# Attention with two input buffers: row maxima split half a quad ahead, value products issued two steps at a time

## What was changed

- Units are now split into `AHEAD` (query blocks 0 and 1 and the first three query tiles of block 2: 69 units) and `BEHIND` (the rest: 71). The units `BEHIND` of quad G run in steps 0 to 19 of quad G itself, the units `AHEAD` of quad G+1 in steps 20 to 39 of quad G. The stage ahead of the first quad (now "ramp") has the 69 units `AHEAD` of quad 0 alone; the last quad has its own 71 units `BEHIND`.
- Queries, keys and values have two buffers instead of three; quad G+1 (instead of G+2) is loaded at the start of quad G.
- `probs` has four buffers instead of two. Value products are issued at even steps, those of steps s-2 and s-1 one after the other.
- The accumulated output is copied by ScalarE after the first half of the exponentials of the step `kt == 1` (before: after those of `kt == 0`); its transposition comes one step later.

```diff
-BUFS = 3
+BUFS = 2
+PROBS = 4
...
-MAX_FROM, MAX_TO = 1, 39
 SLOTS = 4
+AHEAD = [u for u in range(NU) if UNITS[u][0] < 2 or (UNITS[u][0] == 2 and UNITS[u][1] < 3)]
+BEHIND = [u for u in range(NU) if u not in AHEAD]
+HALF = 20
+TURN_AFTER, Y_AFTER = 6, 4
...
+def spread_units(at, ahead, units, begin, until):
+
+    cost = [UNITS[u][2][1] * UNITS[u][4] + 70 + (1000 if closes(u) else 0) for u in units]
+    room = [(GT - max(0, kt * P - qb * GT)) + 200 if begin <= s < until else 0
+            for s, (qb, kt) in enumerate(STEPS) for _ in range(SLOTS)]
+    place, used, passed_room = 0, 0, room[0]
+    for u, c in zip(units, cost):
+        while (used + c / 2) * sum(room) > passed_room * sum(cost):
+            place += 1
+            passed_room += room[place]
+        at.append((place, (ahead, u)))
+        used += c
...
+    at = []
+    spread_units(at, 0, BEHIND, 0, HALF)
     if kind != "last":
...
+        spread_units(at, 1, AHEAD, HALF, NS)
...
+    for place, (ahead, u) in at:
+        events[place].append(("unit", (ahead, u)))
+        if closes(u):
+            wanted.append((place + TURN_AFTER, ("max", (ahead, UNITS[u][0]))))
...
-        probs = sb("probs", [P, 2, QUAD, GT])
+        probs = sb("probs", [P, PROBS, QUAD, GT])
...
-                need(sp, sT_mm, NP * G)
+                wait_apart(sp, sT_mm, NP * G, passed)
                 for j in range(2):
-                    sp.wait_ge(qk_in[j], 192 * (G + 2))
-                load_quad(sp, kept, qs_dram, ks_dram, G + 2, (G + 2) % BUFS)
+                    wait_apart(sp, qk_in[j], 192 * (G + 1 if kind == "middle" else 1), passed)
+                ahead = G + 1 if kind == "middle" else 1
+                load_quad(sp, kept, qs_dram, ks_dram, ahead, (place + 1) % BUFS if kind == "middle" else 1)
...
-                        elif k == 2 and (s or kind != "first"):
+                        elif k == 2 and s % 2 == 0 and (s or kind != "first"):
+                            values(pe, G, buf, s - 2)
                             values(pe, G, buf, s - 1)
...
-                if s == 0 and kind != "first":
-                    take_o(act, G - 1, NG - 1)
-                if s and kt == 0:
-                    take_o(act, G, qb - 1)
+                    if p == 0 and kt == 1:
+                        if qb:
+                            take_o(act, G, qb - 1)
+                        elif kind != "first":
+                            take_o(act, G - 1, NG - 1)
```

More of the change, by code:

```diff
@@ L584 @@
 NS, NU, NP = len(STEPS), len(UNITS), 2 * len(STEPS)
-MAX_FROM, MAX_TO = 1, 39
 SLOTS = 4
-def script(kind):
-    at = {}
-    end = NS * SLOTS - 1
-    if kind != "last":
[L600 to L611, removed]
+AHEAD = [u for u in range(NU) if UNITS[u][0] < 2 or (UNITS[u][0] == 2 and UNITS[u][1] < 3)]
@@ new lines, with closes @@
+BEHIND = [u for u in range(NU) if u not in AHEAD]
+HALF = 20
+TURN_AFTER, Y_AFTER = 6, 4
+def closes(u):
+    return u + 1 == NU or UNITS[u + 1][0] != UNITS[u][0]
+def spread_units(at, ahead, units, begin, until):
[9 more added lines that the diff above has]
+        used += c
@@ L612, in script @@
+def script(kind):
+    if kind == "ramp":
+        order = []
+        for u in AHEAD:
+            order.append(("unit", (1, u)))
+        for qb in range(2):
+            last = order.index(("unit", (1, max(u for u in AHEAD if UNITS[u][0] == qb))))
+            order.insert(last + TURN_AFTER, ("max", (1, qb)))
+        return [[order] + [[]] * (SLOTS - 1)]
+    at = []
+    spread_units(at, 0, BEHIND, 0, HALF)
+    if kind != "last":
+        spread_units(at, 1, AHEAD, HALF, NS)
     events = [[] for _ in range(NS * SLOTS)]
-    for u, place in at.items():
-        events[place].append(("unit", u))
@@ L623, in script, with count @@
+    for qb in range(-1 if kind != "first" else 0, NG - 1):
+        last = -1 if qb < 0 else max(s for s in range(NS) if STEPS[s][0] == qb)
+        wanted.append(((last + Y_AFTER) * SLOTS, ("y", qb)))
     for place, event in sorted(wanted):
-        events[min(place, end)].append(event)
+        events[min(place, NS * SLOTS - 1)].append(event)
     return [events[s * SLOTS:(s + 1) * SLOTS] for s in range(NS)]
 OWN_MAX = 4
-EVENTS = NU + 2 * NG
+def count(kind, whats):
+    return sum(event[0] in whats for slots in script(kind) for events in slots for event in events)
@@ L634, in events_before, with own_links, before @@
+def own_links(kind):
+    return count(kind, ("y",)) + OWN_MAX * sum(event[0] == "unit" and closes(event[1][1]) for slots in script(kind)
+                                               for events in slots for event in events)
+ANY = ("unit", "max", "y")
+def before(G, of):
+    if isinstance(G, int) and G < 1:
+        return 0 if G < 0 else of("ramp")
+    return (G - 1) * of("middle") + (of("ramp") + of("first"))
 def events_before(G):
-    if isinstance(G, int) and G < 1:
-        return 0 if G < 0 else NU + NG
@@ L637, in events_before @@
-    return EVENTS * G + NU + NG - 1
+    return before(G, lambda kind: count(kind, ANY))
 def links(G):
-    if isinstance(G, int) and G < 1:
-        return 0 if G < 0 else OWN_MAX * NG
-    return (OWN_MAX + 1) * NG * G + OWN_MAX * NG - 1
+    return before(G, own_links)
 def attention_phase(nc, kept, qs_dram, ks_dram, v_dram, y_dram, neg_dram):
@@ L688, in load_v @@
         def load_v(sp, G):
-            need(sp, v_ok, G)
+            wait_apart(sp, v_ok, G, passed)
             sp.dma_start(v_stage[:].rearrange("p t h d -> p t (h d)"),
@@ L693, in ring @@
         def ring(G, kind):
-            banks_of, n = RING[kind == "maxima"], 0
+            banks_of, n = RING[kind == "ramp"], 0
             for s, slots in enumerate(script(kind)):
@@ L702, in ring_free, with sync_part @@
         def ring_free(pe, G, kind, n):
-            need(pe, ring_read, events_before(G) + max(0, n + 1 - len(RING[kind == "maxima"])))
+            need(pe, ring_read, events_before(G) + max(0, n + 1 - len(RING[kind == "ramp"])))
         def sync_y(sp, G, qb, event_no):
-            sp.wait_ge(ring_read, event_no)
+            wait_apart(sp, ring_read, event_no, passed)
             sp.dma_start(y_dram[bass.ds(G, 1), qb * GT:(qb + 1) * GT, :].rearrange("g (t p) c -> p (g t) c", p=P),
                          ys[:, qb % 2, :, :, :].rearrange("p t h d -> p t (h d)")).then_inc(y_out[qb % 2], 16)
-        def sync_part(sp, G, kind, ahead):
+        def sync_part(sp, G, place, kind):
@@ L713, in sync_part @@
             if kind in ("first", "middle"):
                 load_v(sp, G + 1)
-            if ahead:
-                need(sp, sT_mm, NP * G)
+            if kind in ("ramp", "middle"):
+                wait_apart(sp, sT_mm, NP * G, passed)
                 for j in range(2):
-                    sp.wait_ge(qk_in[j], 192 * (G + 2))
-                load_quad(sp, kept, qs_dram, ks_dram, G + 2, (G + 2) % BUFS)
-            for _, _, (what, qb), n, _ in ring(G, kind):
+                    wait_apart(sp, qk_in[j], 192 * (G + 1 if kind == "middle" else 1), passed)
+                ahead = G + 1 if kind == "middle" else 1
+                load_quad(sp, kept, qs_dram, ks_dram, ahead, (place + 1) % BUFS if kind == "middle" else 1)
@@ L722, in sync_part @@
+            for _, _, (what, which), n, _ in ring(G, kind):
                 event_no = events_before(G) + n + 1
                 if what == "max":
+                    ahead, qb = which
                     sp.wait_ge(ring_read, event_no)
                     sp.dma_start(neg_dram[qb].rearrange("k h t q -> (k h t) q"), neg_rows[:]).then_inc(neg_out, 16)
-                    sp.wait_ge(neg_out, 16 * (NG * (G + 1) + qb + 1))
-                    sp.dma_start(q_in[KR:KRM, bass.ds((G + 1) % BUFS * QUAD, QUAD), qb * GT:(qb + 1) * GT],
+                    sp.wait_ge(neg_out, 16 * (NG * (G + ahead) + qb + 1))
+                    sp.dma_start(q_in[KR:KRM, bass.ds((place + ahead) % BUFS * QUAD, QUAD), qb * GT:(qb + 1) * GT],
@@ L729, in sync_part @@
                                  neg_dram[qb].rearrange("k h t q -> k h (t q)")).then_inc(rows_in[qb], 16)
-                elif what == "y" and qb < 0:
+                elif what == "y" and which < 0:
                     sync_y(sp, G - 1, NG - 1, event_no)
                 elif what == "y":
-                    sync_y(sp, G, qb, event_no)
+                    sync_y(sp, G, which, event_no)
         def values(pe, G, buf, s):
@@ L745, in values @@
             if kt >= 4 * qb:
-                pe.wait_ge(masked, NT * G + (kt if s >= 0 else -1) + 1)
+                pe.wait_ge(masked, NT * G + (kt if s >= 0 else kt - NT) + 1)
             else:
@@ L749, in values @@
             for h in range(QUAD):
-                mm = pe.matmul(o_ps[32 * h:32 * h + 32, lo:GT], v[:, kt, h, :], probs[:, s % 2, h, lo:GT],
+                mm = pe.matmul(o_ps[32 * h:32 * h + 32, lo:GT], v[:, kt, h, :], probs[:, s % PROBS, h, lo:GT],
                                start=(kt == 0), stop=(kt == (qb + 1) * 4 - 1), tile_position=(0, 32 * h))
```

(77 more changed lines are left out.)

## The computation

```python
x = L0_attn_x                                  # [2, 2048, 256]
h = _layernorm(x) * (1 + ca) + sa
q, k, v = split(h @ w_attn + b_attn)           # 16 heads of 16
att = einsum('bhqd,bhkd->bhqk', q, k) * hd ** -0.5
att = softmax(where(causal, att, -inf))
y = einsum('bhqk,bhkd->bhqd', att, v)
x = x + ga * (y @ w_proj + b_proj)
...
```

## Baseline

| what | value |
|---|---|
| time, median of 3 runs (lowest to highest) | 1510.62 us (1509.53 to 1510.74) |
| the profiled execution: its own time, its span | 1512.66 us, 1510.9 us |
| TensorE (PE) busy | 1350.6 us, 89% |
| VectorE (DVE) busy | 1174.7 us, 78% |
| ScalarE (ACT) busy | 754.0 us, 50% |
| DVE reductions into `part_max` (1120) | 682.4 us, mean 667 ns |
| ACT exponentials into `probs` (640) | 541.3 us, mean 895 ns |
| PE score products for the maxima, mask products (L772, L775) | 418.5 us, 109.0 us |
| PE score products of the steps (L787) | 338.9 us |
| PE value products (L750) | 302.6 us |

### Its profile

One profiled execution on the slowest core, in us unless ns is written; L12 is line 12 of the kernel. 1 busy time (PEld: TensorE's weight loads), 2 busy tenths in 40 slices (PEclk: granted clock), 3 DMA queues, 4 the chain that ended last, 5 costly groups with the idle time before them and its releaser, 6 DMA issues. The chain is left out here.

```text
span 1510.9 us, 24923 instructions
## 1 busy us (share of the span) xinstructions
PE 1350.6 (89%) x7558; PEld 615.8 (41%) x7558; DVE 1174.7 (78%) x2228; ACT 754.0 (50%) x1036; POOL 284.4 (19%) x320
## 2 busy tenths in 40 slices
PE   4299728899999999999899999999997899999998
PEld 1155412233343333333333333333221466666665
DVE  4888779978888788788688788788401788888885
ACT  2256500056666666666566666666686233333332
POOL 3411070010010010110110100100111333333332
PEclk8589955589999999999899999999998799999999
DMA  5046794070070070160160160000000111111100
GB/s 155 0 149 179 194 144 46 1 99 13 1 107 10 5 107 6 24 88 5 35 80 5 31 81 5 19 10 6 8 4 18 42 42 36 38 42 42 40 26 18
DMA packets 115125, 74.08 MB, mean 49 GB/s; under 512 B 75337, under 2 KB 108107, under 8 KB 115019
## 3 DMA queue, kind: packets, MB, share of 16 engines
q1 hardware_dynamic: 111306, 69.57, 24.3%
q10 hardware_dynamic: 3712, 3.15, 0.7%
HBM read 47.13 MB, written 25.56 MB: 48 GB/s over the span
## 5 line engine op out<-in xcount | busy, mean ns | idle before, releaser
L827 DVE TENSOR_REDUCE part_max<-banks 128x1 f32<-128x512 f32 (+3 forms) x1120 | 682.4, 667 | 126.0 <-PE banks L775 73.8
L865 ACT ACTIVATE probs<-banks 128x1024 f32<-128x1024 f32 (+3 forms) x640 | 541.3, 895 | 422.3 <-PE banks L787 421.1
L772 PE MATMUL banks<-k_in,q_in 96*128 96x512 bf16 (+3 forms) x1280 | 418.5, 375 | 31.0 <-PEq L357 13.0
L787 PE MATMUL banks<-q_in,k_in 99*128 99x512 bf16 (+3 forms) x1280 | 338.9, 355 | 8.0 <-issue 4.4
L750 PE MATMUL banks<-probs,v_in 128*32 128x512 f32 (+3 forms) x2560 | 302.6, 545 | 3.1 <-POOL probs L920 2.4
L772 PEld LDWEIGHTS banks<-k_in,q_in 96*128 96x128 bf16 x1280 | 117.2, 101 | 342.0 <-DVE part_max L827 248.0
L920 POOL TENSOR_SCALAR_AFFINE_SELECT probs<-probs 128x512 f32<-128x512 f32 x128 | 81.2, 634 | 845.3 <-ACT probs L865 845.3
L787 PEld LDWEIGHTS banks<-q_in,k_in 99*128 99x128 bf16 x1280 | 111.4, 99 | 133.1 <-ACT probs L865 45.7
L775 PE MATMUL banks<-mask_q,identb 128*128 128x128 bf16 x512 | 109.0, 237 | 0.0
L1284 PE MATMUL banks<-wdT_g,h2T 128*128 128x256 f32 (+1 forms) x384 | 94.8, 389 | 4.2 <-ACT h2T L1216 4.2
L750 PEld LDWEIGHTS banks<-probs,v_in 128*32 128x32 f32 x2560 | 50.9, 108 | 111.8 <-issue 99.7
(11 more groups left out here) (138 smaller groups left out, 1193.8 us busy)
## 6 DMA issues: line engine op xcount, KB each, us to landing
q_in<-q_parts SPq DMA_DIRECT2D x48, 192.0 KB, 10.7
k_in<-k_parts SPq DMA_DIRECT2D x48, 192.0 KB, 11.9
q_parts<-parts SPq DMA_DIRECT2D x16, 384.0 KB, 2.9
k_parts<-parts SPq DMA_DIRECT2D x16, 384.0 KB, 5.6
v_quads<-vs SPq DMA_DIRECT2D x32, 128.0 KB, 4.0
v_stage<-v_quads SPq DMA_DIRECT2D x8, 512.0 KB, 4.8
y_quads<-ys SPq DMA_DIRECT2D x32, 128.0 KB, 2.0
yt<-y_quads SPq DMA_DIRECT2D x32, 128.0 KB, 2.3
```

The lines of the kernel that those rows point to most:

```text
L772: mm = pe.matmul(banks[:, bank, at:at + keys], q_in[0:KR, first + i, q0:q0 + P], k_in[0:KR, first + i, j * GT:j * GT + keys], start=True, ...
L787: mm = pe.matmul(sT[:, h, lo:GT], k_in[:, buf * QUAD + h, kt * P:(kt + 1) * P], q_in[:, buf * QUAD + h, qb * GT + lo:(qb + 1) * GT], start ...
L827: dve.reduce_max(part_max[:, qb % 2, h0:h0 + nh, t, j:j + 1], banks[:, bank, 0:nh * keys].rearrange("p (h k) -> p h k", h=nh), AX.X).then_ ...
L865: act.activation(probs[:, s % 2, 2 * p:2 * p + 2, lo:GT], sT[:, 2 * p:2 * p + 2, lo:GT], ACT.Exp)\
```

## Expected

The prediction took VectorE to bound the stage of maxima ahead of the first quad, and TensorE to hide the ring in the last quad. Its sum was 1510.6 - 29 + 18 - 8 = 1492 us, between 1462 and 1518.

## On the chip

The kernel needs nearly the same time, 0.47% more.

The kernel after took 1515.61 us (median of 20 runs, 1509.01 to 1526.81) against 1510.68 us before: a ratio of 1.0047, interval 1.0028 to 1.0065. It is 0.5% slower; 1492 us and faster was forecast.

What follows compares the result with a forecast made beforehand.

Steps and rivals of the forecast that it cites:

- The stage ahead of the first quad: Maxima before quad 0: moving 71 of 140 reductions saves some 43 us, 14 us return in the last quad, net -29 us.
- Pairing: Value products of two steps issued together: 16 us saved over 320 steps, part returned by bursts starving VectorE's banks, -8 us.
- The late rows of maxima: Block 2's maxima, queued behind the next quad's loads, arrive after step 12 needs them: 3 us in each of six quads, +18 us.
- The way to the other side: VectorE runs dry in each double burst, TensorE waits in odd steps: 0.3 us per pair, about 1548 us; slower given 0.19.

## Review

### Why the prediction was wrong

The main cause first: issuing the value products of two steps together costs 36.6 us in this kernel. With the products issued one step at a time, the copy of the output back at its old place and everything else kept, it takes 1479.03 us instead of 1515.61 us. The pairing thus gives back all that the moved maxima save, 31 us, and 5 us more. The later copy was not run alone; but with half of the reductions and half of the exponentials left out, the kernel with pairs and later copy is the faster one (1452.02 against 1459.36 us), so the copy is no fixed cost of this size.

- **The stage ahead of the first quad.** Forecast: half of it goes, 43 us, and 14 us come back in the last quad, -29 us net. Right. The first exponential came 45.6 us earlier; without the pairing the last quad was 10.0 us longer than before (91.0 against 81.0 us) and the seven others 1.9 us longer together. The 1.9 us are a balance that the forecast did not look at: among other things TensorE's wait for the negated maxima, 10.1 us before, is gone, and 4.4 us for late rows and 4.9 us more for VectorE's ring banks came. The kernel with the split alone is 31 us faster by the runs.
- **Pairing, the step that failed.** Forecast: -8 us, from 16 us saved on the products less a part for "bursts that starve VectorE's three banks". Measured: +36.6 us, wrong in sign. The saving is there, and twice as large: value products fell from 302.6 to 268.8 us busy, and a pair takes 1.92 us where two single groups take 1.07 us each. The Trainium skill's page "TensorEngine Tiling (Array Packing)", section Key Properties, says that a change of tiling mode drains TensorE; that pairs, with half as many changes, take less time agrees (0.22 us per pair), though no run here tells a drain from another start-up cost. What was misjudged is the price. For those 1.92 us TensorE hands nothing to the other two engines. VectorE has three banks to reduce at most, about 1.9 us by four reductions in 2.48 us, and in truth less: when a burst begins it has 1.0 us of work left (median of 84 bursts). That about covers a single group of 1.07 us, and not a pair. Over the quads it idled 160.7 us in 146 gaps of 1.10 us mean, against 118.6 us in 253 gaps of 0.47 us with single products. It is then behind, and TensorE waits for its banks, 32.2 us against 10.3 us (3.1 us of each ahead of quad 0).
- **ScalarE, the term that was missing.** The forecast named VectorE alone. ScalarE's exponentials are fed by the same engine through four score banks, and ScalarE too has only 1.1 us of work left when a burst begins; TensorE's wait for them is 12.7 us with pairs, 9.7 us of it in the last quad, and 0.8 us without. Halving the reductions (maxima of half the columns left out) cut the pairing's cost from 36.6 to 7.4 us, halving the exponentials to 19.3 us, and halving both made the pairs 7.3 us faster than single products. That last figure is what pairing gains here when both engines have time to catch up; it still holds a longer wait for late rows, 20.3 us with pairs against 12.7 us. That ScalarE's load matters is thus shown; by which way it holds up the first seven quads, where TensorE waits only 3.0 us for it, stays open.
- **The late rows of maxima.** Forecast: TensorE comes to block 2 about 30 us into a quad, the rows after 33 us, 3 us lost in each of six quads, +18 us. The mechanism was right and the size was off: the write did queue 13.3 us behind the loads, but in the slower quads with pairs TensorE came to block 2 only 32.4 us after the loads began (quad 1), and the trace shows no wait for rows. In the kernel without pairs it was 4.4 us in five waits, and moving the load behind these rows brought 7.9 us. In the quicker kernel with pairs and half of the reductions and exponentials left out it was 20.3 us.
- **The way to the other side.** VectorE running dry was named, at 0.3 us per pair and 1548 us, and counted as unlikely. That was the mechanism; it measured 36.6 us over 160 pairs, 0.23 us per pair with the shorter products already counted, and the 18 us for late rows, which the 1548 us hold, did not come. What was in hand against the -8 us: in a middle quad of 111 us the reductions alone fill 85 us, so lost time is hard to make up for. The forecast quoted these 77%, but the length of a double burst, some 2 us, was never set against the work that VectorE has left when a group of value products begins. The trace of the kernel before shows it, 1.1 us (median of quads 0 to 6).

The sum with the measured terms: -45.6 (stage ahead) + 10.0 (last quad) + 1.9 (the other quads, late rows included) by the profiles of single executions, + 36.6 (pairing) by the runs, is +2.9 us; +4.9 us was measured.

### What to carry to other kernels

An engine that feeds two others through a few banks should hand out work evenly: before joining two of its long groups, compare the joined length with the work that the waiting engines have left when the group begins, read from a trace (here 1.0 and 1.1 us against 1.92 us). The number of banks misleads, since they are seldom full. In these runs joining paid only where both engines had slack to catch up. Shorter busy time of a group is not a gain by itself; read the idle time of the engines behind it, by gaps and their mean. The Trainium skill's "Perfetto Trace Analysis", section Optimization Strategy, says that the same gap coming back on the engine that should be saturated can mean too little SBUF or PSUM for the next tile. TensorE's 91 waits for one of three ring banks, 32.2 us in all, may be of that kind; no run had a fourth bank, so it is not shown.

### What was not expected of the hardware

- The turn of the program's loop over quads cost TensorE 3.0 and 2.6 us idle in the kernel with the split alone, and behind it the granted clock stood at 0.50, the lower of its two levels (1.2 GHz of 2.4), for 7 and 10 us. With two buffers instead of three the loop turns twice instead of once. Written out, with the next quad's load issued late in both, the kernel was 14.2 us faster (1456.96 against 1471.13 us). The trace of the looped one shows 5.3 us of idle time at the two turns; where the rest lies was not traced.
- Moving the next quad's load behind the rows of maxima brought 7.9 us (1479.03 to 1471.13 us) where the wait that it removes showed 3.0 us of idle time less (4.4 to 1.4 us). In the profile with the late load the granted clock never fell inside the middle quads, at nearly unchanged idle time at the loop's turns (5.3 against 5.6 us); why it held there was not tried.
- The kernel with pairs spread over 18 us in its 20 runs, with mean granted clocks from 0.936 (1526.8 us) to 0.950 (1509.0 us); that of before over 7 us. What sets it was not tried.
